# An explicit order for the last four tiles on each engine, a shorter last residual, and unread products in TensorE's waits

**Trace summary.** How to read it: one execution, slowest core, us unless ns; L and a number is a source line. 1 busy time by engine, 2 the same in 40 slices (tenths; PEclk the granted TensorE clock), 3 DMA queues, 4 the chain that set the end, 5 groups by cost and what they waited for, 6 DMA issues and landing times.

```text
span 498.2 us, 10893 instructions; the slowest of 8 cores (490.3 to 498.2 us)
## 1 busy us (share of the span) xinstructions
PE 444.5 (89%) x3558; PEld 330.5 (66%) x3558; DVE 369.6 (74%) x959; ACT 332.9 (67%) x624; POOL 231.8 (47%) x223
## 2 busy tenths in 40 slices
PE   3897999976889998789999999999999999999964
PEld 3364557854468686566777777777776776786853
DVE  5725567678578886788888888798897888878742
ACT  1525767453467786666777787776886877776754
POOL 0000003025286564657657656755756765764500
PEclk9997999999799999899999999999999999989995
DMA  6895330000000200021100120003100100000000
GB/s 171 252 283 144 138 129 1 2 0 0 1 6 8 86 1 2 2 53 48 41 0 4 39 100 3 1 2 78 63 2 1 43 3 1 1 3 1 3 1 17
DMA packets 22003, 21.58 MB, mean 43 GB/s; under 512 B 7230, under 2 KB 19132, under 8 KB 21052
## 3 DMA queue, kind: packets, MB, share of 16 engines
q1 hardware_dynamic: 21516, 20.41, 14.3%
q10 hardware_dynamic: 432, 0.46, 0.3%
HBM read 20.67 MB, written 0.20 MB: 42 GB/s over the span
## 4 chain that ended last, share of the span: by engine, by line
PE 73%; DVE 7%; ACT 7%; SPq 4%; issue 4%; DMA 3%; POOL 1%; DVEq 0%; ACTq 0%; POOLq 0%
PE ps L736 13%; PE ps L589 12%; PE ps L431 11%; PE ps L720 8%; PE ps L684 7%; PE ps L521 6%; PE ps L763 6%; ACT arena L1002 4%; PE ps L791 3%; DMA arena<-const_own_mask 3%; PE ps L507 2%; PE ps L539 2%; PE ps L546 2%; PE ps L679 2%; SPq L370 1%
## 5 line engine op out<-in xcount | busy, mean ns | idle before, releaser
L736 PEld LDWEIGHTS ps<-arena,wvo 128*128 128x128 f32 x608 | 72.8, 193 | 28.7 <-ACT arena L1002 21.1
L736 PE MATMUL ps<-arena,wvo 128*128 128x128 f32 (+1 forms) x608 | 76.0, 279 | 16.2 <-ACT arena L1002 16.2
L431 PE MATMUL ps<-ident,arena 128*128 128x128 f32 x511 | 77.7, 283 | 12.7 <-DMA ident<-const_eye 5.5
L431 PEld LDWEIGHTS ps<-ident,arena 128*128 128x128 f32 x511 | 60.9, 146 | 34.0 <-issue 17.9
L589 PE MATMUL ps<-wqk,xa 128*128 128x512 f32 x156 | 76.9, 615 | 1.8 <-ACT xa L938 1.8
L1510 POOL TENSOR_TENSOR arena<-arena 128x512 f32<-128x512 f32 x38 | 48.4, 1274 | 50.5 <-DVE arena L1271 50.4
L1531 POOL TENSOR_TENSOR arena<-arena,small 128x512 f32<-128x512 f32 x40 | 41.8, 1046 | 52.4 <-DVE small L1313 52.2
L1516 POOL TENSOR_TENSOR arena<-arena 128x512 f32<-128x512 f32 x40 | 50.7, 1269 | 23.3 <-DVE arena L1281 23.3
L1540 POOL TENSOR_TENSOR arena<-arena,small 128x512 f32<-128x512 f32 (+1 forms) x38 | 36.3, 956 | 35.6 <-DVE small L1355 35.6
L1002 ACT ACTIVATE arena<-ps 128x1024 f32<-128x1024 f32 (+1 forms) x38 | 35.4, 931 | 18.3 <-PE ps L720 18.2
L720 PE MATMUL ps<-arena 64*128 64x256 f32 x272 | 43.0, 402 | 0.2 <-ACT arena L995 0.2
(11 more groups left out here) (138 smaller groups left out, 875.3 us busy)
## 6 DMA issues: line engine op xcount, KB each, us to landing
wqk<-in_L_ffn_Wqkv SPq DMA_DIRECT2D x6, 1024.0 KB, 9.1
w1b<-in_L_ffn_W SPq DMA_DIRECT2D x6, 341.0 KB, 3.9
arena<-const_own_mask SPq DMA_DIRECT2D x1, 1216.0 KB, 15.1
arena<-in_L_attn_x SPq DMA_DIRECT2D x4, 256.0 KB, 8.0
KT<-values_by_channel SPq DMA_DIRECT2D x2, 512.0 KB, 8.9
KT<-in_L_ffn_Wo SPq DMA_DIRECT2D x2, 512.0 KB, 10.6
arena<-values_by_channel SPq DMA_DIRECT2D x2, 512.0 KB, 10.9
arena<-in_L_ffn_Wo SPq DMA_DIRECT2D x2, 512.0 KB, 12.5
```

Source lines behind the costliest of these rows:

```text
L431: return nc.tensor.transpose(o, i, ident[0:n, 0:n])
L736: last = mm(op[:, c:].rearrange("p (w q) -> p w q", q=W), wvo[:, o:o + P], y4[:, c // W:, j // 2, j % 2, :], start=(h == FIRST_OUT and j = ...
```

**Timings so far.**

| | before |
|---|---|
| time, median of 3 (lowest to highest) | 500.68 us (498.2 to 513.63) |
| profiled execution, its own time | 500.01 us |
| span of the profiled core (core 7) | 498.2 us |
| spans of the other cores | 490.3 to 494.6 us |
| mean granted TensorE clock, core 7 and core 1 | 0.969 |
| mean granted TensorE clock, the other cores | 0.981 to 0.985 |
| busy PE, DVE, ACT, POOL on core 7 | 89%, 74%, 67%, 47% |
| PE's share of the chain that ended last | 73% |

**Reference program.**

```python
x = L0_attn_x                                    # (1, 2048, 128)
h = _layernorm(x) * (1 + ca) + sa                # sa, ca, ga, sb, cb, gb from silu(c) @ wmod
x = x + ga * causal_attention(h, Wq, bq, Wk, bk, Wv, bv)   # softmax over the whole 256 x 256 matrix
h = _layernorm(x) * (1 + cb) + sb
for i in range(6):                               # 16 heads of 64, windows of 32
    h = attn_layer(shift_tokens(h), Wqkv[i], q_scale[i], k_scale[i], Wo[i]) + h
    h = ffn_layer(shift_tokens(h), ln_g[i], ln_b[i], W1[i], b1[i], W2[i], b2[i]) + h
x = x + gb * h
# attn_layer: q, k normalised, rotated; softmax over this window and the one before; @ Wo
# ffn_layer: layer norm, (a + b1a) * gelu(gate + b1g) @ W2 + b2, hidden size 341
# shift_tokens: the second 64 channels come from the token before
```

**Change tried.** The loops end earlier (n up to 17 on TensorE and VectorE, up to 16 on ScalarE, up to 18 on GpSimd), and what they had left is written out as a list of calls, in an order of its own on each engine. The functions called and the tiles are those of before. Three things are new: `in_between(k)`, k products of the identity into bank 7 that nobody reads, in three places of TensorE's list; `output_residual`, which in the last layer writes straight to `x1` (x1 + gb * xb, then + gb * b2, then, once `down` is done, + gb * down), with `gb2` = gb * b2 computed once; and TensorE's last transposes wait for `v_xa`, since `v_fin` is gone. The order in which TensorE, VectorE and ScalarE end:

```diff
-        v_fin, t_fin, a_fin = sem("v_fin"), sem("t_fin"), sem("a_fin")
+        t_fin, a_fin = sem("t_fin"), sem("a_fin")
...
+            def in_between(k):
+
+                for _ in range(k):
+                    mm(bank(7)[:, 0:P], ident[:, :], ident[:, :], start=True, stop=True)
...
-            for n in range(1, E + 3):
+            for n in range(1, 18):
                 values(n - 3, 1)
                 queries_by_channel(n - 2, 1)
...
+            scores(19, 0)
+            keys_by_channel(19, 1)
+            queries_by_channel(19, 1)
+            output(18, 1)
+            scores(19, 1)
+            down(17, 0)
+            ffn_tokens(18)
+            probs_by_key(19, 0)
+            down(17, 1)
+            down(17, 2)
+            normed_by_channel(18)
+            values(19, 0)
+            gate(18)
+            probs_by_key(19, 1)
+            up(18)
+            values(19, 1)
+            output(19, 0)
+            output(19, 1)
+            down(18, 0)
+            down(18, 1)
+            ffn_tokens(19)
+            down(18, 2)
+            in_between(8)
+            normed_by_channel(19)
+            in_between(2)
+            gate(19)
+            up(19)
+            in_between(4)
+            down(19, 0)
+            down(19, 1)
+            down(19, 2)
+
             for i, t in enumerate(OUT_TILES):
-                pe.wait_ge(v_fin, i + 1)
+                need(pe, "v_xa", TILES.index((L - 1, t)))
                 tr(bank(i)[:, 0:P], x1[:, P * t:P * t + P]).then_inc(t_fin, 1)
...
-            for n in range(E + 3):
+            for n in range(0, 17):
                 values_kept(n - 3, 1)
...
+            exponentials(19, 0)
+            variance_root(18)
+            exponentials(19, 1)
+            probs_kept(19, 0)
+            ffn_normed(18)
+            gelu_tables(18)
+            probs_kept(19, 1)
+            values_kept(19, 0)
+            gelu(18, 2)
+            gelu(18, 0)
+            values_kept(19, 1)
+            gelu(18, 1)
+            exp_tables(18)
+            variance_root(19)
+            gelu_tables(19)
+            ffn_normed(19)
+            gelu(19, 0)
+            gelu(19, 2)
+            gelu(19, 1)
+            exp_tables(19)
...
+            def output_residual(e):
+
+                c = low(e)
+                o = tile(e) * P + c
+                n = P - c
+                need(dve, "v_xb", e)
+                for j, r in enumerate(HALVES):
+                    last = V.scalar_tensor_tensor(out=x1[r, o:o + n], in0=xb[r, o + 1 + j:o + 1 + j + n],
+                                                  scalar=gbf[r, :], in1=x1[r, o:o + n], op0=ALU.mult, op1=ALU.add)
+                link(last)
+                link(V.tensor_scalar(x1[:, o:o + n], x1[:, o:o + n], gb2, None, ALU.add))
+                need(dve, "t_w2", e)
+                V.scalar_tensor_tensor(out=x1[:, o:o + n], in0=w2p[:, c:], scalar=gbf, in1=x1[:, o:o + n],
+                                       op0=ALU.mult, op1=ALU.add).then_inc(S["v_xa"], 1)
+
             def ffn_residual(e):
-                if full(e):
+                if full(e) and layer(e) == L - 1:
+                    output_residual(e)
+                elif full(e):
...
-                    if layer(e) == L - 1:
-                        need(dve, "v_xa", e)
-                        for j, r in enumerate(HALVES):
-                            last = V.scalar_tensor_tensor(out=x1[r, o:o + n], in0=xa[r, PAD + o + j:PAD + o + j + n],
-                                                          scalar=gbf[r, :], in1=x1[r, o:o + n], op0=ALU.mult,
-                                                          op1=ALU.add)
-                        last.then_inc(v_fin, 1)
...
+            attention_residual(19)
+            ffn_statistics(19)
+            inverse_deviation(19)
+            ffn_normalised(19)
+            ffn_residual(18)
+            hidden_gated(19, 0)
+            hidden_gated(19, 1)
+            hidden_gated(19, 2)
+            ffn_residual(19)
```

More of the change, by code:

```diff
@@ L160, in program @@
         ccol, sig, silu = cols(1), cols(1), cols(1)
-        modT, ca1, cb1, gaf, gbf, tmpa, tmpb = cols(6), cols(1), cols(1), cols(1), cols(1), cols(2), cols(2)
+        modT, ca1, cb1, gaf, gbf, gb2, tmpa, tmpb = cols(6), cols(1), cols(1), cols(1), cols(1), cols(1), cols(2), cols(2)
         bqc, bkc = cols(1), cols(1)
@@ L852, in _ @@
                 down(n - 3, 2)
+            values(15, 1)
+            keys_by_channel(16, 1)
+            queries(17, 0)
+            keys(17, 0)
+            queries_by_channel(16, 1)
+            keys(17, 1)
+            output(15, 1)
+            probs_by_key(16, 0)
+            queries(17, 1)
+            ffn_tokens(15)
+            values(16, 0)
+            scores(16, 1)
+            windows(17)
+            normed_by_channel(15)
+            output(16, 0)
+            gate(15)
+            up(15)
@@ new lines, in _ @@
+            queries_by_channel(17, 0)
+            keys_by_channel(17, 0)
+            down(15, 0)
+            down(15, 1)
+            down(15, 2)
+            scores(17, 0)
+            probs_by_key(16, 1)
+            queries(18, 0)
+            keys_by_channel(17, 1)
+            values(16, 1)
+            keys(18, 0)
+            keys(18, 1)
+            output(16, 1)
+            queries_by_channel(17, 1)
+            probs_by_key(17, 0)
+            ffn_tokens(16)
+            queries(18, 1)
@@ new lines, in _ @@
+            values(17, 0)
+            scores(17, 1)
+            normed_by_channel(16)
+            output(17, 0)
+            gate(16)
+            queries_by_channel(18, 0)
+            up(16)
+            keys_by_channel(18, 0)
+            windows(18)
+            down(16, 0)
+            down(16, 1)
+            down(16, 2)
+            scores(18, 0)
+            queries(19, 0)
+            probs_by_key(17, 1)
+            keys(19, 1)
+            keys_by_channel(18, 1)
+            values(17, 1)
@@ new lines, in _ @@
+            keys(19, 0)
+            queries_by_channel(18, 1)
+            output(17, 1)
+            queries(19, 1)
+            probs_by_key(18, 0)
+            ffn_tokens(17)
+            scores(18, 1)
+            values(18, 0)
+            normed_by_channel(17)
+            windows(19)
+            output(18, 0)
+            queries_by_channel(19, 0)
+            up(17)
+            probs_by_key(18, 1)
+            gate(17)
+            keys_by_channel(19, 0)
+            values(18, 1)
+            scores(19, 0)
@@ L1095, in _ @@
                     query_squares(n, 0)
+            values_kept(14, 1)
+            key_squares(16, 0)
+            key_squares(16, 1)
+            keys_kept(15, 1)
+            queries_kept(15, 1)
+            query_squares(16, 1)
+            probs_kept(15, 0)
+            norm_roots(16)
+            values_kept(15, 0)
+            variance_root(14)
+            exponentials(15, 1)
+            gelu_tables(14)
+            ffn_normed(14)
+            keys_kept(16, 0)
+            queries_kept(16, 0)
@@ new lines, in _ @@
+            gelu(14, 0)
+            gelu(14, 1)
+            gelu(14, 2)
+            probs_kept(15, 1)
+            window_tokens(16)
+            exp_tables(14)
+            exponentials(16, 0)
+            keys_kept(16, 1)
+            query_squares(17, 0)
+            values_kept(15, 1)
+            key_squares(17, 0)
+            queries_kept(16, 1)
+            key_squares(17, 1)
+            probs_kept(16, 0)
+            query_squares(17, 1)
+            variance_root(15)
+            values_kept(16, 0)
@@ new lines, in _ @@
+            norm_roots(17)
+            ffn_normed(15)
+            exponentials(16, 1)
+            gelu_tables(15)
+            gelu(15, 2)
+            gelu(15, 0)
+            gelu(15, 1)
+            queries_kept(17, 0)
+            keys_kept(17, 0)
+            window_tokens(17)
+            exp_tables(15)
+            probs_kept(16, 1)
+            exponentials(17, 0)
+            query_squares(18, 0)
+            values_kept(16, 1)
+            key_squares(18, 0)
+            key_squares(18, 1)
@@ new lines, in _ @@
+            keys_kept(17, 1)
+            queries_kept(17, 1)
+            probs_kept(17, 0)
+            variance_root(16)
+            query_squares(18, 1)
+            values_kept(17, 0)
+            norm_roots(18)
+            ffn_normed(16)
+            exponentials(17, 1)
+            gelu_tables(16)
+            gelu(16, 1)
+            gelu(16, 0)
+            gelu(16, 2)
+            queries_kept(18, 0)
+            keys_kept(18, 0)
+            window_tokens(18)
+            exp_tables(16)
@@ new lines, in _ @@
+            query_squares(19, 0)
+            probs_kept(17, 1)
+            exponentials(18, 0)
+            key_squares(19, 1)
+            keys_kept(18, 1)
+            values_kept(17, 1)
+            key_squares(19, 0)
+            queries_kept(18, 1)
+            query_squares(19, 1)
+            probs_kept(18, 0)
+            variance_root(17)
```

(151 more changed lines are left out.)

**Estimate beforehand.** TensorE was taken to set the pace at first in the last 40 us, then one dependent chain; 1.7 + 1.3 + 2.0 = 5.0 us off 500.7 gave 495.7 us, between 490.5 and 500.0.

**After the run.** New time over old: 0.9897, so faster.

The changed kernel took 494.61 us (median of 6, 490.85 to 510.67) beside 507.15 us for the kernel before (median of 6, 498.02 to 518.97). Both medians hold executions in which a whole die ran at a lower clock; without these the times are 498.02 to 500.68 us before and 490.85 to 494.81 us after, and their ratio is 0.9897, 95% interval [0.9848, 0.9946], so 1.0% less.

A forecast was written before the change was run, and what follows sets the result against it.

The forecast's parts named there:

- term for the last chain: Behind the last tile's second projection: 1.7 us from clock and transposes plus 1.3 us from residual and down at full clock.
- term for the order: Last 40 us: last tile's attention starts earlier, down of the tile before moves into a wait, idle partly filled; 2.0 us.
- The clock falls in the tail and the products hold it: Last chain: unread products fill TensorE's waits, clock stays full, gate and up take 1.57 us, not 2.90; gain 1.3 us.
- clock and residual terms: Last chain: full clock gains 1.3 us in gate and up, 0.4 us in transposes; residual with down at full clock 1.3 us.
- The residual and down: Last chain: only one pass of about 0.35 us needs down, which runs at full clock; together they save 1.3 us.
- The 0.4 us for three transposes: End of the last chain: with the clock kept at full, the three single transposes give another 0.4 us.
- One pass after down, the rest hidden behind it: Last tile's residual: one pass of about 0.35 us follows down; half passes and bias, about 1.0 us, run during down.
- the four products ahead of it: Last chain: the four unread products ahead of down may cost 0.4 us, behind VectorE's work.
- moving down behind the last projection: End of the order: down of the tile before the last, 1.0 us, moves behind the last projection into a wait.
- The way to the slower side: Fixed orders put an instruction ahead of one with ready input, engines wait, last chain stands bare; ends near 503.5 us.
- ring of waits: Engines wait for each other in a ring of some 8 us over four tiles, under the fixed orders.

The follow-up runs named there:

- the last tile's moves without the rest: Kernel before with new residual and products; only tile 19's output calls, tile 18's down (TensorE) and tile 18's residual (VectorE) moved: ratio 1.0026.

**Why the total came near the forecast and its terms did not.**

The forecast was 5.0 us less, 1.0%. The medians, 507.15 and 494.61 us, lie 12.5 us apart, two and a half times as much, but the ratio between the kernels is 0.9897, and the profiles show 4.7 us as the change's: 100.45 + 11.65 = 112.1 us before and 97.7 + 9.65 = 107.4 us after, on cores without disturbance. The first number of each sum is the stretch from the norm statistics of tile 13 to those of tile 19, the last tile (the first stretch); the second is what follows to the end (the tail). That these agree with the forecast is luck. Its term for the last chain, 3.0 us, was 1.0 us too large (measured 2.0), and its term for the order, 2.0 us, was 0.7 us too small (measured 2.7).

**The main cause: TensorE idles less in the reordered steps, and its clock no longer falls in the last chain.** Of the 4.7 us, 2.7 come before the last tile's norm and 2.0 behind it. With only the order put back, the first stretch was 100.9 us against 97.7 us; with only the residual put back the tail was 10.45 us against 9.7 us; with only the unread products taken out it was 10.95 us on most cores, 11.75 us on two.

**"The clock falls in the tail and the products hold it": right.** Before, TensorE was busy 0.63 of 4.1 us while the layer norm ran, the granted clock went to 0.5, and gate and up took 2.4 to 2.9 us in place of 1.57. With the products it stayed at 1.0 on all eight cores through gate, up and down. The Trainium skill, "TensorE: Matmul & The Clock Gate", Part 1, says that activity releases a throttle that is the default, and that the clock has two levels, 1.2 and 2.4 GHz; every level granted in these traces is 0.5 or 1.0 of full speed, so they agree. The Trainium skill says in the same part that the number of slow products at a kernel's start varies from run to run, and puts the penalty of the ramp under 1% of a typical span: here, with the fall at the end, the same program's tail without the products took 10.95 or 11.75 us, which is 0.3% or 0.4% of the span more than with them.

**The step that failed in the tail: its clock and residual terms were sized on one core, the slowest.** That core's clock stayed at half from 487.8 us to the end of its span, and its tail was 12.6 us; six of the eight had tails of 11.6 us, because their clock came back during down. For that core the forecast is right (12.6 to 9.7 us is 2.9), for the six it is 1.9 to 2.0 us. The residual and down were given 1.3 us; the residual alone measured 0.8 us, and what was left was down at half clock, so the clock's effect, not the residual's. The 0.4 us for three transposes did not exist on those cores: the last transpose took 0.33 us before and after (0.47 us on the slowest core before).

**"One pass after down, the rest hidden behind it": only half right.** Down at full clock ends at 481.1 us, and the two half passes and the bias, which VectorE starts when the last hidden part is done, end at 481.44 us. These three VectorE instructions are on the chain; nothing in them needs the hidden part, and moving them ahead of it was not tried. Down is off the chain, so the four products ahead of it, for which the forecast allowed 0.4 us, cost nothing that shows.

**The step that failed in the order: it was counted only where TensorE idles most, in the last 40 us.** The forecast gave the order 2.0 us, out of 3.5 us of idle, 1.0 of it by moving down behind the last projection. That half is exact: down put back between the last two projections cost 1.0 us (98.7 against 97.7 us). But TensorE's new list covers the last 81 us (from 403.8 us of 484.5 on core 6 of the changed kernel). What it mainly removes is the wait of `output` for ScalarE's copy of the values: five of these waits, 4.4 us, are gone. Two of them, 1.21 and 1.12 us, stood in the last tile; the other three, 0.84, 0.41 and 0.85 us, in tiles 16 to 18, at 416 to 452 us on core 3, ahead of what the forecast counted. Not all of the 4.4 us was gained: waits for the norm and for GpSimd grew, so the idle time fell by 2.55 us. By place, TensorE's waits fell from 3.4 to 2.5 us between the statistics of tile 13 and those of tile 18, and from 3.7 to 2.1 us between those of tiles 18 and 19.

With scores, values and output of tiles 16 to 18 put back as they were, waits of 0.84, 0.78 and 1.05 us came back at those places, so the cover is what removes them. How much of the 2.7 us each part of the order causes stays open, since no part stands by itself: putting back these three tiles' local order cost 4.3 us of idle time beside the clock, more than the whole order brings, and the last tile's moves without the rest made the first stretch longer, 104.1 us or more in place of 100.9 us. What the new orders of ScalarE, VectorE and GpSimd do apart from TensorE's was not tested.

**The way to the slower side was real for other lists.** The forecast named a ring of waits that costs the time back. The changed kernel lost no time to one, but one `output` call per tile moved ahead of the scores made the engines wait in turn: 7.6 us on a core with full clock throughout, and 1.0% slower than the kernel before.

**What to carry to other kernels.**

Size a term of the tail on several cores, not only on the slowest: here the slowest was the one whose clock was low for longest, and its rows gave 3.0 us where six of eight cores gave 2.0 us. Between a product and the next product that needs its copied result, put independent work of the same engine, and look for that wait in every repetition, not only where the idle is densest. Judge one move of a tuned order together with the others, because the last tile's moves cost over 3 us alone, and one of them pays 1.0 us in the full list. Keep TensorE busy in a last dependent chain with products that nobody reads, as long as they don't delay it: here gate and up began 3.15 us behind the last statistics with and without them.

**What the runs showed of the hardware that was not expected.**

The clock can fall in the middle of the kernel, with TensorE far from idle. In the kernel with scores, values and output of three tiles put back in the old order, all five cores with a first stretch of 103.9 to 104.0 us had one stretch of 3.4 us at half clock, at nearly the same place of the program. The windows on core 6 around it:

```profile
432.00:435.70 3.70, 2.57 (x20) 2.00 (x18) 3.44 (x11) 1.26 (x4) 1.45 (x2) 1.00 0.01 4
435.70:439.10 3.40, 3.11 (x14) 3.14 (x15) 0.94 (x2) 3.18 (x7) 3.05 (x3) 0.51 0.00 0
439.10:444.00 4.90, 4.90 (x56) 3.75 (x55) 3.47 (x10) 3.40 (x6) 2.62 (x3) 0.99 0.01 3
```

TensorE was busy 2.57 of the 3.7 us before the drop and 3.11 of the 3.4 us in it, then had the full clock again. Its two gaps there, 0.78 and 0.64 us, stand on either side of an output call; the clock fell during the second. Yet the kernel with the outputs ahead of the scores kept the full clock on one core in the same part, with 11.4 us of idle in the stretch. Such a fall costs time beside the waits themselves, here 1.9 us of busy time (94.9 us in the first stretch against 93.0 us in the changed kernel). That the short waits bring it about is not shown, nor why some cores have it and others not. Such stretches also make part of the spread between cores: in the kernel before, cores 1 and 7 had one at 436.8 and 440.0 us and needed 102.1 us where the others needed 100.45 us.
